# Two of eight experts fetched as f32 with the cast on the way, and a new order of the first block's fetches

## What was changed

Only experts 0 to 5 (`NCAST`) are cast into the tables in DRAM, twelve tensors spread over the 32 iterations in place of sixteen. The rows of experts 6 and 7 are fetched by the blocks from the f32 tensors, in two halves, with the DMA casting on the way. As the program does not know which expert a block has, every block issues three gathers for each tensor (one of bf16, two of f32), and the indices make all rows of the wrong ones be skipped; before the f32 gathers GpSimd waits until the bf16 gather of the same buffer has landed. The table gets the added indices. Ahead of the first block the order of the gathers is changed: the tokens of block 0 and its weights go before the lists of blocks 2 and 3 and before the weights of block 1.

```diff
+NCAST = 6
+NF32 = NCOL
+def fetches(b):
+    return sum(3 if n < NF32 else 1 for n in range(b % 2, b + 1, 2))
...
-    ew1 = dt("ew1", [NEXP * 128, KT * DH], F32, kind="ExternalInput")
+    ew1 = dt("ew1", [NEXP * 128 * 2, KT * DH // 2], F32, kind="ExternalInput")
...
-    w1s = dt("w1s", [NEXP * 128, KT * DH], BF16, kind="Internal")
+    w1s = dt("w1s", [NCAST * 128, KT * DH], BF16, kind="Internal")
...
-                if i % 2 == 0 and i < 4 * NEXP:
-                    n = i // 4
-                    rows = slice(n * 128, (n + 1) * 128)
-                    signal = cast_out if n else cast0_out[i // 2 % 2]
-                    if i % 4 == 0:
-                        e.dma_start(w1s[rows, :], ew1[rows, :], max_dma_last_dim=8192
-                                    ).then_inc(signal, 16)
-                    else:
-                        e.dma_start(w2s[rows, :], ew2[rows, :], max_dma_last_dim=8192
-                                    ).then_inc(signal, 16)
+                for n in range(2 * NCAST):
+                    if n * NCH // (2 * NCAST) == i:
+                        rows = slice(n // 2 * 128, (n // 2 + 1) * 128)
+                        dst, src = ((w1s, ew1), (w2s, ew2))[n % 2]
+                        e.dma_start(dst[rows, :], src[:, :].rearrange("(r q) n -> r (q n)", q=2)[rows, :],
+                                    max_dma_last_dim=8192
+                                    ).then_inc(cast_out if n >= 2 else cast0_out[n], 16)
...
             def weights_in(b, dst, table, signal):
                 e.indirect_dma_start(
-                    dst[b % 2], None, table[:, :],
+                    dst[b % 2], None, table[0:NCAST * 128, :] if b < NF32 else table[:, :],
                     bass.IndirectOffsetOnAxis(widx[:, b:b + 1], 0),
...
+            def other_in(b, dst, source, signal):
+                if b >= NF32:
+                    return
+                e.wait_ge(signal[b % 2], 16 * (fetches(b) - 2))
+                for q in range(2):
+                    e.indirect_dma_start(
+                        dst[b % 2][:, q * half // 2:(q + 1) * half // 2], None, source[:, :],
+                        bass.IndirectOffsetOnAxis(widx32[:, q, b:b + 1], 0),
+                        bounds_check=last_half, oob_is_err=False).then_inc(signal[b % 2], 16)
...
-            for b in range(4):
+            for b in range(2):
                 list_in(b)
+            for n in range(NT):
+                e.wait_ge(t_out[n], 16 * count(n, NT))
+            e.wait_ge(pad_out, 48)
+            tokens_in(0)
             for b in range(2):
                 bias1_in(b)
-            e.wait_ge(pad_out, 48)
-            for n in range(NT):
-                e.wait_ge(t_out[n], 16 * count(n, NT))
-            tokens_in(0)
-            e.wait_ge(cast_out, 16 * 2 * (NEXP - 1))
+            for b in range(2, 4):
+                list_in(b)
+            e.wait_ge(cast_out, 16 * (2 * NCAST - 2))
+            e.wait_ge(w1_pre, 16)
+            weights_in(0, w1b, w1s, w1_in)
+            e.wait_ge(w2_pre, 16)
+            weights_in(0, w2b, w2s, w2_in)
+            other_in(0, w1b, ew1, w1_in)
+            other_in(0, w2b, ew2, w2_in)
             e.wait_ge(r1_mm, NG * KT)
             weights_in(1, w1b, w1s, w1_in)
-            e.wait_ge(w1_pre, 16)
-            weights_in(0, w1b, w1s, w1_in)
             tokens_in(1)
-            e.wait_ge(w2_pre, 16)
-            weights_in(0, w2b, w2s, w2_in)
...
             weights_in(1, w2b, w2s, w2_in)
             for b in range(2):
                 bias2_in(b)
+            other_in(1, w1b, ew1, w1_in)
+            other_in(1, w2b, ew2, w2_in)
...
                     weights_in(b + 2, w1b, w1s, w1_in)
+                    other_in(b + 2, w1b, ew1, w1_in)
...
                     weights_in(b + 2, w2b, w2s, w2_in)
                     bias2_in(b + 2)
+                    other_in(b + 2, w2b, ew2, w2_in)
...
-                e.wait_ge(w1_in[b % 2], 16 * (b // 2 + 1))
+                e.wait_ge(w1_in[b % 2], 16 * fetches(b))
...
-                e.wait_ge(w2_in[b % 2], 16 * (b // 2 + 1))
+                e.wait_ge(w2_in[b % 2], 16 * fetches(b))
...
+                step.done(e.tensor_scalar(raw, ee, NCAST - 0.5, None, ALU.is_ge))
...
+                step.done(e.tensor_tensor(skip[:, 0:NF32], same[:, 0:NF32], raw[:, 0:NF32], ALU.max))
+                step.wait()
+                then(e.scalar_tensor_tensor(widx[:, :], skip, float(SKIP), wf,
+                                            ALU.mult, ALU.add))
...
+                for q in range(2):
+                    step.done(e.tensor_scalar(widx32[:, q, :], wk[:, 0:NF32], 2.0,
+                                              2.0 * SKIP + q, ALU.mult, ALU.add))
```

More of the change, by code:

```diff
@@ L176, in build @@
     rb2_b = dt("rb2_b", [128, NEXP], F32, kind="ExternalInput")
-    ew1 = dt("ew1", [NEXP * 128, KT * DH], F32, kind="ExternalInput")
+    ew1 = dt("ew1", [NEXP * 128 * 2, KT * DH // 2], F32, kind="ExternalInput")
     eb1_rows = dt("eb1_rows", [NEXP * 128, KT2], F32, kind="ExternalInput")
-    ew2 = dt("ew2", [NEXP * 128, KT2 * E], F32, kind="ExternalInput")
+    ew2 = dt("ew2", [NEXP * 128 * 2, KT2 * E // 2], F32, kind="ExternalInput")
     eb2 = dt("eb2", [NEXP, E], F32, kind="ExternalInput")
@@ L190, in build @@
     slots = dt("slots", [NROW, 3], F32, kind="Internal")
-    w1s = dt("w1s", [NEXP * 128, KT * DH], BF16, kind="Internal")
-    w2s = dt("w2s", [NEXP * 128, KT2 * E], BF16, kind="Internal")
+    w1s = dt("w1s", [NCAST * 128, KT * DH], BF16, kind="Internal")
+    w2s = dt("w2s", [NCAST * 128, KT2 * E], BF16, kind="Internal")
     with ExitStack() as ctx:
@@ L276, in build @@
         ss = temp(2 * NCOL).rearrange("p (a c) -> p a c", a=2)
-        isS, bey, ee, vv, tt, same, wf = [temp(NCOL) for _ in range(7)]
+        isS, bey, ee, vv, tt, same, wf, raw, skip, wk = [temp(NCOL) for _ in range(10)]
         fS = temp(8)
@@ L346, in build @@
         widx = sb("widx", [128, NCOL], U32)
+        widx32 = sb("widx32", [128, 2, NF32], U32)
         lst = [sb(f"lst{i}", [128, 2, 3], F32) for i in range(NL)]
@@ L646, in blocks_gpsimd @@
         def blocks_gpsimd(e):
-            last_row, last_token = e.to_reg(NEXP * 128 - 1), e.to_reg(NTOK + NPAD - 1)
+            last_row, last_token = e.to_reg(NCAST * 128 - 1), e.to_reg(NTOK + NPAD - 1)
             last_expert = e.to_reg(NEXP - 1)
@@ L679, in bias2_in @@
                     bounds_check=last_expert, oob_is_err=False).then_inc(eb2_in[b % 2], 16)
+            last_half, last_cast = e.to_reg(NEXP * 128 * 2 - 1), e.to_reg(NCAST * 128 - 1)
             def weights_in(b, dst, table, signal):
                 e.indirect_dma_start(
-                    dst[b % 2], None, table[:, :],
+                    dst[b % 2], None, table[0:NCAST * 128, :] if b < NF32 else table[:, :],
                     bass.IndirectOffsetOnAxis(widx[:, b:b + 1], 0),
-                    bounds_check=last_row, oob_is_err=False).then_inc(signal[b % 2], 16)
+                    bounds_check=last_cast if b < NF32 else last_row, oob_is_err=False).then_inc(signal[b % 2], 16)
@@ L1315, in block_table @@
                 step.done(e.tensor_copy(eidx[:, :], wf))
-                step.done(e.scalar_tensor_tensor(widx[:, :], same, float(SKIP), wf,
-                                                 ALU.mult, ALU.add))
+                step.done(e.tensor_copy(skip[:, 0:NCOL], same))
+                step.wait()
+                step.done(e.tensor_tensor(skip[:, 0:NF32], same[:, 0:NF32], raw[:, 0:NF32], ALU.max))
+                step.wait()
+                then(e.scalar_tensor_tensor(widx[:, :], skip, float(SKIP), wf,
+                                            ALU.mult, ALU.add))
+                then(e.tensor_tensor(skip[:, 0:NF32], same[:, 0:NF32], skip[:, 0:NF32],
+                                     ALU.subtract))
+                then(e.scalar_tensor_tensor(wk[:, 0:NF32], skip[:, 0:NF32], float(SKIP),
+                                            wf[:, 0:NF32], ALU.mult, ALU.add))
+                for q in range(2):
+                    step.done(e.tensor_scalar(widx32[:, q, :], wk[:, 0:NF32], 2.0,
+                                              2.0 * SKIP + q, ALU.mult, ALU.add))
                 step.done(e.tensor_copy(bidx[:, 0:2], ee[:, 0:2]))
@@ L1498 @@
         "rb2_b": f32(np.broadcast_to(g["L0_ffn_rb2"], (128, NEXP))),
-        "ew1": by_partition(g["L0_ffn_ew1"]),
+        "ew1": by_partition(g["L0_ffn_ew1"]).reshape(NEXP * 128 * 2, -1),
         "eb1_rows": f32(g["L0_ffn_eb1"].reshape(NEXP, KT2, 128).transpose(0, 2, 1)
                         .reshape(NEXP * 128, KT2)),
-        "ew2": by_partition(g["L0_ffn_ew2"]),
+        "ew2": by_partition(g["L0_ffn_ew2"]).reshape(NEXP * 128 * 2, -1),
         "eb2": g["L0_ffn_eb2"],
```

## The program it belongs to

```python
# x [8, 4096, 1024]; H=16 heads of 64; 8 experts, 2 for each token
def attn(x):
    q, k = lrpe(x @ Wq), lrpe(x @ Wk)            # silu, then rotary
    out = tril(q k^T) v                          # linear attention per head, no softmax
    out = out * sigmoid(x @ Wg1 @ Wg2)
    return (layernorm(out) * gamma + beta) @ Wo
def ffn(t):
    logits = silu(t @ rw1 + rb1) @ rw2 + rb2
    w = softmax(top_2(logits))
    eh = silu(einsum('td,edh->teh', t, ew1) + eb1)    # ew1 [8, 1024, 2048]
    eo = einsum('teh,ehd->ted', eh, ew2) + eb2        # ew2 [8, 2048, 1024]
    return t + einsum('te,ted->td', w, eo)
x = x + layernorm(attn(layernorm(x)))
x = x + layernorm(ffn(layernorm(x)))
```

## Baseline

| what | value |
|---|---|
| median of 3 runs | 2338.31 us (2297.26 to 2476.49) |
| profiled execution, own time | 2283.26 us |
| its span (slowest core, core 1) | 2281.7 us |
| busy: PE, DVE, ACT, POOL | 1852.6, 867.9, 849.0, 934.9 us |
| spans of the eight cores | 2193.0 to 2281.7 us |

### Profiler output for the unedited kernel

One profiled execution on the slowest core, in us unless ns is written; L12 is line 12 of the kernel. 1 busy time (PEld: TensorE's weight loads), 2 busy tenths in 40 slices (PEclk: granted clock), 3 DMA queues, 4 the chain that ended last, 5 costly groups with the idle time before them and its releaser, 6 DMA issues.

```text
span 2281.7 us, 39398 instructions; the slowest of 8 cores (2193.0 to 2281.7 us)
## 1 busy us (share of the span) xinstructions
PE 1852.6 (81%) x14147; PEld 1136.2 (50%) x14147; DVE 867.9 (38%) x1436; ACT 849.0 (37%) x1442; POOL 934.9 (41%) x1201
## 2 busy tenths in 40 slices
PE   2888779788879798744999999999999987899600
PEld 0444334444444444423666666666666655666400
DVE  0554546454546464522222222222222221132168
ACT  1466446565656565521222222222222222222123
POOL 3444545555555565433333333333333333333035
PEclk8989889899999998966999999999999998899855
DMA  9999999999999999755333736864335979753998
GB/s 201 167 143 148 146 159 159 127 139 132 140 137 141 140 141 132 130 142 185 57 57 57 213 57 171 255 163 106 57 56 150 325 234 302 217 139 60 284 288 343
DMA packets 99616, 365.03 MB, mean 160 GB/s; under 512 B 24909, under 2 KB 25661, under 8 KB 96100
## 3 DMA queue, kind: packets, MB, share of 16 engines
q0 software_dynamic: 61584, 241.85, 57.7%
q1 hardware_dynamic: 33236, 103.89, 17.5%
q10 hardware_dynamic: 4608, 16.78, 1.9%
HBM read 582.37 MB, written 165.24 MB: 328 GB/s over the span
## 4 chain that ended last, share of the span: by engine, by line
PE 51%; DMA 29%; DVE 10%; issue 4%; POOL 2%; ACT 1%; another core or an unknown queue 1%; SPq 1%; DVEq 0%; POOLq 0%; ACTq 0%
DMA wB<-x 17%; PE pb L996 11%; PE pa L979 10%; PE pc L979 10%; PE pa L996 9%; DMA ys<-scr,lst 5%; DVE st L1184 4%; PE pb L845 3%; PE pc L752 3%; DMA wA<-ys 2%; DMA scr<-x 2%; DMA wA<-Wk 2%; DVE wB L1425 1%; PE pb L752 1%
## 5 line engine op out<-in xcount | busy, mean ns | idle before, releaser
L1133 ACT ACTIVATE scr<-pa,eb1b 128x256 bf16<-128x256 f32 (+1 forms) x312 | 140.0, 454 | 726.4 <-PE pa L979 644.9
L666 POOL DMA_INDIRECT scr<-ts,lst x71 | 67.1, 946 | 481.9 <-DVE scr L1355 448.8
L733 POOL DMA_INDIRECT ys<-scr,lst x71 | 114.1, 1607 | 204.5 <-DVE scr L1361 153.1
L752 PE MATMUL pc<-wA,scr 128*128 128x512 bf16 x512 | 131.5, 416 | 80.0 <-DVE lsb L1201 58.3
L1337 DVE COPY scr<-pT 128x1024 bf16<-128x1024 bf16 x32 | 22.1, 692 | 423.4 <-PE pT L1008 423.4
L1133 ACT ACTIVATE scr<-pc,eb1b 128x256 bf16<-128x256 f32 (+1 forms) x312 | 137.2, 454 | 114.0 <-PE pc L979 103.8
L524 POOL TENSOR_SCALAR ve<-mv 128x1 f32<-128x1 f32 x128 | 35.5, 277 | 347.5 <-DVE mv L1186 345.6
L979 PE MATMUL pa<-scr,wA 128*128 128x256 bf16 x1280 | 154.6, 274 | 15.4 <-DMA wA<-w1s,widx 14.5
L979 PE MATMUL pc<-scr,wA 128*128 128x256 bf16 x1280 | 153.2, 273 | 1.5 <-issue 1.5
L979 PEld LDWEIGHTS pa<-scr,wA 128*128 128x128 bf16 x1280 | 125.5, 98 | 36.1 <-issue 17.1
L996 PE MATMUL pa<-wA,scr 128*128 128x512 bf16 x640 | 142.4, 381 | 0.0
(11 more groups left out here) (190 smaller groups left out, 3400.7 us busy)
## 6 DMA issues: line engine op xcount, KB each, us to landing
w1s<-ew POOLq DMA_DIRECT2D x8, 4096.0 KB, 53.5
w2s<-ew POOLq DMA_DIRECT2D x8, 4096.0 KB, 49.4
ys<-zero SPq DMA_DIRECT2D x32, 512.0 KB
wB<-x SPq DMA_DIRECT2D x28, 512.0 KB, 26.6
x1s<-wB SPq DMA_DIRECT2D x28, 512.0 KB, 15.1
wA<-ys SPq DMA_DIRECT2D x20, 512.0 KB, 15.6
out<-wA ACTq DMA_DIRECT2D x20, 512.0 KB, 8.0
ts<-scr SPq DMA_DIRECT2D x32, 256.0 KB, 26.4
```

The source lines that it names most:

```text
L666: e.indirect_dma_start(xg[b % 2][:, j, :], None, ts_[:, :], bass.IndirectOffsetOnAxis(ids[:, j, 0:1], 0)).then_inc(xg_in[b % 2], 16)
L733: e.indirect_dma_start(ys[:, :], bass.IndirectOffsetOnAxis(ids[:, j, 0:1], 0), yo[:, n, :], None, bounds_check=last_token, compute_op=ALU. ...
L752: m = e.matmul(dst[:, nh * 512:(nh + 1) * 512], lhs[:, k, :], w[:, k, nh * 512:(nh + 1) * 512], start=(k == 0), stop=(k == KT - 1))
L1133: e.activation(hT[:, m, cols], ph[m % 4][:, cols], AF.Silu, bias=eb1b[b % 4][:, m:m + 1]).then_inc(h_ev, 1)
```

## A guess before measuring

The prediction took the DMA engines to set the pace in the attention stage. From 2283 us it took 90 for attention and 10 for the new order, added 70 for the blocks: 2253, stated as 2255, range 2175 to 2350 us.

## Measured

New time over old: 1.067, so slower.

The changed kernel takes 2478.56 us (median of 4 runs, 2452.38 to 2540.74), the kernel before 2322.01 us beside it: ratio 1.067, 95% interval 1.057 to 1.077. It is slower. Some executions of any kernel run longer, with a lower granted clock on one die; the ratios leave these out, so a ratio need not be the quotient of the medians beside it. On one die (four of the eight cores) of each chip used, which one differs between chips, the trace shows waits of VectorE and ScalarE whose releaser it calls "remote". They come to 34 to 55 us for a core of that die before and 40 to 208 us in the changed kernel.

A forecast was written before the change was run, and what follows sets the result against it.

The forecast's parts named there:

- The attention returns 90 us: Attention stage: four fewer casts relieve the full DMA engines; 90 us returned, under ceilings of 126 and 129.5 us.
- The step from a full DMA to the wait that it ends: Attention stage: DMA busy 0.99 to 1.00, mostly with casts, whose cost on the path is VectorE's 129.5 us waits for x.
- The new order ahead of block 0 saves 10 us: First block: its 11.4 us wait for a gather into `wA`, behind block 1's weights, shrinks by about 10 us.
- The f32 fetches cost 70 us: Blocks: casting fetches of two experts cost 30 us while pairs run and another 40 us from 1700 to 2120 us.
- A casting fetch was put at 35 us: Blocks: a casting fetch lands in 35 us, between 18.8 and 53.5, so 16 us more for each of about eight tensors.
- the price of the blocks: Blocks: fetches of the two experts read twice the bytes with the cast, adding 70 us in all.
- Most of this hides: Blocks while pairs run: DMA at 0.55 and TensorE not waiting hide most of the added fetch time, leaving 30 us.
- The case given for a slower kernel, 2463 us: Blocks: casting fetches take 53.5 us, holding back queued tokens and stores; 2463 us unhidden, slower by over 2% chance 0.24.

## Review

### Why the prediction was wrong

The forecast was 2255 us in a range of 2175 to 2350, most likely faster; the kernel is 6.7% slower (ratio 1.067, 1.057 to 1.077), 2478.56 us against 2322.01 us.

**The main cause.** GpSimd issues the gathers of weights, tokens and biases and the stores of the sums in one order, and the change put a wait for a landing into that order twice for each block, with four more gathers. Core 6 is the changed kernel's slowest. Before, GpSimd there had 542 us of spare time, spent waiting for the engines that compute, in a block stage (from the first weight gather to the last) of 1005 us. In the changed kernel it waits 642 us for landings and is busy 159 us more, its spare time is 44 us, and the stage takes 1320 us. With the waits and the added gathers kept but all experts cast, so that no weight was fetched as f32, that stage still took 1244 us and the kernel 8.6% more than before. With the wait alone the stage took 1148 us and the kernel 2.7% more; with the added gathers alone that core's stage took 1014 us. The other three cores of that die show the same order: -5 to 4 us with the added gathers alone, 44 to 126 us with the wait alone, 122 to 236 us with both. Moving the f32 gathers back in the order, all fetches kept, took the stage on four other cores from 1207 to 1243 us down to 1132 to 1159.

One thing stays open. With the added gathers alone the whole kernel still took 2386.95 us against 2286.48, because two cores of the other die were slower; in the traced execution of that kernel (2512.45 us) the rows show VectorE and ScalarE on that die waiting for releases that it calls "remote". On core 6 of the changed kernel such waits are 13 us of the stage, so they do not make its time, but they help to set the slowest core of other kernels here.

**The attention returns 90 us: right.** On the eight cores VectorE's wait for x fell by 76 to 98 us (from between 117 and 137 us to between 34 and 60), and the blocks begin 66 to 109 us earlier. With all sixteen casts back in the otherwise changed kernel this wait was 115 to 126 us again. The step from a full DMA to the wait that it ends held.

**The new order ahead of block 0 saves 10 us: not seen.** With that order alone the ratio is 0.999 (0.995 to 1.004), an interval that still holds 10 us. The wait that the forecast meant to save, 11.4 us for block 0's weights, did go or fell to 3 us, as they now stand ahead of block 1's (still behind the lists of blocks 2 and 3). But TensorE waits for block 0's tokens before that, 23.3 us on the slowest core before and 19.2 us with the new order.

**The f32 fetches cost 70 us: near, in part by luck.** A casting fetch was put at 35 us; one landed within 31 us. On core 6 the stage is 76 us longer with the f32 fetches than without (1320 against 1244), but over the eight cores the difference runs from -12 to 76 us. And what they lengthen there is GpSimd's waits for landings (642 us against 574), not TensorE's waits for weights as forecast: those are 22.7 us, and 24.5 us in the same rows with nothing fetched as f32. Where the f32 gathers had been moved back in the order, TensorE waited 109 us for f32 weights on one core, more than forecast.

**The step that failed** is the price of the blocks, which was added up from the f32 fetches alone. "Most of this hides" was read from TensorE that does not wait and DMA at 0.55. Both were true, and neither is the resource that the change uses up. The prediction has no term for GpSimd's time, neither for the wait for each bf16 gather to land nor for the 156 added issues of 1.0 us, though the diff shows both. This term, put at nothing without a reason, measured 239 of the 315 us by which core 6's stage grew. GpSimd, busy 35% of the time in the old trace, became the engine that sets the pace through time in which it is not busy at all. The case given for a slower kernel, 2463 us, named late tokens and late stores of sums, which is what was seen, but put them down to slow f32 fetches in the queue. They stand behind a wait in the issuing engine: with nothing fetched as f32, TensorE still waited 107 us for tokens and 106 us for sums on core 6, against 144 and 124 in the changed kernel. That 2463 is close to the measured time is luck.

### What to carry to other kernels

Before a wait goes into the order of an engine that issues prefetches, add up what it brings into one round of that engine's loop, the added issues and the landing that the engine will stand still for, and set it against the time that the engine now spends waiting for the compute engines. If the sum is over that spare time, the engine sets the pace. If it is under, the change is not free yet, since it counts where in the order the wait stands: here the wait alone came to 524 us of landings against 542 us of spare time, and the stage still grew from 1005 to 1148 us, as the next block's tokens and the stores of the sums stood behind it. If a transfer must wait for another one, put it behind what the next step needs; the Trainium skill ("DMA: Bandwidth & Descriptors", Rules for kernel authors) says to issue early and to wait late, and here moving the gathers that had to wait behind the tokens and stores took the spans of four cores from between 2348.1 and 2383.6 us down to between 2259.2 and 2292.2.

### What the runs showed of the hardware

- A gather whose rows are all skipped isn't free: 1.0 us of GpSimd, a wait of 2.3 us for its landing in one case, and a wait of 24 us in another where an f32 fetch stood ahead of it. With 156 such gathers the queue carried 84,048 packets in place of 61,584, and 0.1 MB more.
- The profile page's figure of bytes read from HBM counts skipped rows: with those 156 gathers it rises from 582.37 to 1236.68 MB, while the bytes of the DMA queues stay the same.
- On one die VectorE and ScalarE wait for releases that the trace calls "remote", and longer with more gathers on the queue: 34 to 55 us for a core before, 40 to 208 us in the changed kernel, and with the added gathers alone 166.6 us for ScalarE on core 1 between 1060 and 2060 us. Which die it is changed with the chip. What delays them was not found.
- In the changed kernel's block stage, where TensorE idled 283 us in place of 31, its mean granted clock fell from 0.99 to 0.90, and its busy time for the same work rose from 974 to 1037 us.
